# Masked attention, first pass: the mask added by VectorE with the maximum, instead of by TensorE ahead of the scores

**Profiler page.** The page is one execution under the profiler, slowest core; times in us unless marked ns, Lnnn a source line. Parts: engine busy times, 40 slices in busy tenths (PEclk is TensorE's granted clock), DMA queues, the critical chain, the costliest instruction groups (busy, mean ns, idle before and its releaser), DMA issues.

```text
span 1908.9 us, 34183 instructions
## 1 busy us (share of the span) xinstructions
PE 1700.3 (89%) x11916; PEld 1318.4 (69%) x11916; DVE 933.3 (49%) x2466; ACT 886.3 (46%) x1940; POOL 170.7 (9%) x188
## 2 busy tenths in 40 slices
PE   6999988999778999999997999978999579996998
PEld 4888865666556666666665999965666346665887
DVE  3422435555345555555554332235556345555675
ACT  3344424554436766666664444433555325543222
POOL 2100031111102000000000000030111100002000
PEclk9999989999889999999998999988999879997999
DMA  6000002111400000000000000001111011111000
GB/s 210 1 1 0 28 12 51 38 44 32 169 1 4 4 0 3 3 3 3 0 4 26 1 1 0 1 12 34 24 28 29 15 23 24 23 32 59 1 0 23
DMA packets 33512, 46.08 MB, mean 24 GB/s; under 512 B 5092, under 2 KB 29688, under 8 KB 31880
## 3 DMA queue, kind: packets, MB, share of 16 engines
q1 hardware_dynamic: 33416, 44.78, 8.1%
HBM read 30.73 MB, written 1.05 MB: 17 GB/s over the span
## 4 chain that ended last, share of the span: by engine, by line
PE 61%; ACT 15%; DVE 11%; issue 9%; POOL 2%; DMA 1%; ACTq 0%; SPq 0%; DVEq 0%; POOLq 0%
PE probs_ps L762 13%; ACT shared L2308 7%; PE scores L1496 5%; PE scores L750 4%; PE scores L752 4%; PE scores L751 4%; PE probs_ps L1460 4%; PE probs_ps L1463 4%; PE mixed L1476 4%; ACT attn_work L2331 3%; PE scores L1440 3%; PE scores L1442 3%; DVE shared L2247 2%; PE scores L2131 2%; PE misc L2171 2%
## 5 line engine op out<-in xcount | busy, mean ns | idle before, releaser
L762 PEld LDWEIGHTS probs_ps<-w_down,shared 128*128 128x128 f32 x2560 | 300.1, 192 | 8.5 <-issue 0.8
L762 PE MATMUL probs_ps<-w_down,shared 128*128 128x128 f32 x2560 | 302.0, 275 | 0.0
L1680 DVE TENSOR_REDUCE attn_neg_max<-scores 128x4 f32<-128x1024 f32 (+1 forms) x192 | 216.2, 1131 | 116.4 <-PE scores L1442 81.7
L938 DVE SCALAR_TENSOR_TENSOR x<-probs_ps,comb,x 128x128 f32 (+1 forms) x384 | 108.1, 344 | 287.2 <-PE probs_ps L762 285.3
L1055 ACT ACTIVATE shared<-scores,l_small 128x512 f32<-128x512 f32 x256 | 170.0, 691 | 161.7 <-PE scores L752 161.0
L1835 ACT ACTIVATE shared<-probs_ps 128x512 f32<-128x512 f32 (+1 forms) x384 | 195.6, 561 | 95.5 <-PE probs_ps L1463 91.7
L2308 ACT ACTIVATE shared<-scores,wide_neg_max 128x384 f32<-128x384 f32 x256 | 152.1, 594 | 151.6 <-DVE wide_neg_max L2236 125.8
L1463 PE MATMUL probs_ps<-attn_q,attn_k_own 128*128 128x256 f32 (+1 forms) x768 | 193.4, 362 | 0.0
L750 PE MATMUL scores<-attn_q,attn_k_own 128*128 128x512 f32 x384 | 162.0, 422 | 13.0 <-DVE attn_q L839 4.2
L2236 DVE TENSOR_REDUCE wide_neg_max<-scores 128x1 f32<-128x384 f32 x256 | 130.6, 552 | 75.1 <-PE scores L2133 74.5
L752 PE MATMUL scores<-attn_q,attn_k_own 128*128 128x512 f32 x384 | 154.8, 403 | 0.0
(11 more groups left out here) (249 smaller groups left out, 2656.4 us busy)
## 6 DMA issues: line engine op xcount, KB each, us to landing
attn_k_own<-attn_work SPq DMA_DIRECT2D x192, 64.0 KB, 2.0
w_up<-in_l_up SPq DMA_DIRECT2D x6, 1024.0 KB, 10.7
w_down<-in_l_down SPq DMA_DIRECT2D x4, 1024.0 KB, 13.0
attn_work<-in_l_mask SPq DMA_DIRECT2D x8, 512.0 KB, 4.0
attn_ctx<-in_ctx_t SPq DMA_DIRECT2D x24, 128.0 KB, 2.4
attn_w<-in_l_w SPq DMA_DIRECT2D x1, 2048.0 KB
xnt<-in_ctx_t SPq DMA_DIRECT2D x2, 512.0 KB, 6.1
y<-in_ctx_n SPq DMA_DIRECT2D x2, 512.0 KB, 7.1
```

Of the source, the lines that this page charges most:

```text
L762: ins = nc.tensor.matmul(k.probs_ps[:, e % 2, t * P:(t + 1) * P], k.shared[:, e % 2, f * CW + t * P:f * CW + (t + 1) * P], k.w_down[:, e, ...
L1680: nc.vector.tensor_reduce(self.m.neg_max[:, qt, :, g], scores, AX.X, ALU.max, negate=True).then_inc(self.scores_drained.sem, 1)
```

**Timings so far.**

| | before |
|---|---|
| time, median of 3 | 1912.61 us |
| profiled execution: its time, its span | 1910.7 us, 1908.9 us |
| TensorE matmul busy | 1700.3 us (89%) |
| VectorE busy | 933.3 us (49%) |
| ScalarE busy | 886.3 us (46%) |
| mask matmuls of the first pass (L1440), 256 | 102.5 us |
| score matmuls of the first pass (L1442), 256 | 139.0 us |
| maxima (L1680), 192, causal attention included | 216.2 us |

**Reference program.**

```python
scores = jnp.einsum('bhqd,bhkd->bhqk', Q, K) / scale
scores = jnp.where(mask[:, None, :, :] == 0, jnp.float32(-1000000000.0), scores)   # boolean: where(mask, -1e15, scores)
attn = jax.nn.softmax(scores, axis=-1)
out = jnp.einsum('bhqk,bhkd->bhqd', attn, V)
```

**Modification.** TensorE no longer writes the mask in the first pass: each pair of heads has the score matmul alone. VectorE, in place of one reduction over 128 x 4 x 256, runs four operations, one per head: add the mask tile to the scores, times -1, written back over the scores, with the running minimum from 2^120 to the accumulator output. That minimum is the negated maximum. The wait for the mask tile moves from TensorE to VectorE, and GpSimd may overwrite a mask tile when the maxima have drained instead of when the scores are full. The causal attention and all second passes stay.

```diff
@@ t_pass1
         if g == 0 and qt == 0:
             pe.wait_ge(*self.scores_drained(n))
-            if self.kind != "causal":
-                pe.wait_ge(*self.mask_q(b + 1))
...
         for pair in range(2):
             out = k.scores[:, 2 * slot + pair, :]
-            nc.tensor.matmul(out.rearrange("p (i s) -> p i s", i=2), k.ident_bf[:], self.masks(s, 0, qt),
-                             start=True, stop=False)
             ins = nc.tensor.matmul(out, self.m.q[:, s, g, qt * P:(qt + 1) * P],
                                    self.m.k_own[:, s, g, 2 * pair:2 * pair + 2, :].rearrange("p i s -> p (i s)"),
-                                   start=False, stop=True)
+                                   start=True, stop=True)
@@ v_max
-    def v_max(self, dve, use, g, qt):
+    def v_max(self, dve, b, s, use, g, qt):
         k, nc = self.k, self.k.nc
         n, slot = use
+        if g == 0 and qt == 0 and self.kind != "causal":
+            dve.wait_ge(*self.mask_q(b + 1))
         dve.wait_ge(*self.scores_full(n + 1))
+        if self.kind != "causal":
+            apart(dve, k)
+            scores = k.scores[:, 2 * slot:2 * slot + 2, :].rearrange("p a (i s) -> p (a i) s", i=2)
+            for i in range(GH):
+                ins = nc.vector.tensor_tensor_reduce(
+                    out=scores[:, i, :], in0=scores[:, i, :], in1=self.m.mask[:, s, 0, qt, :], scale=-1.0,
+                    scalar=2.0 ** 120, op0=ALU.add, op1=ALU.min, accum_out=self.m.neg_max[:, qt, i, g:g + 1])
+            ins.then_inc(self.scores_drained.sem, 1)
+            return
@@ gpsimd
-            self.g_masks(pool, b, b, self.scores_full(0), self.probs_full(0))
+            self.g_masks(pool, b, b, self.scores_drained(0), self.probs_full(0))
...
-                self.g_masks(pool, b + 2, s, self.scores_full(Step(b).scores), self.probs_full(16 * (b + 1)))
+                self.g_masks(pool, b + 2, s, self.scores_drained(Step(b).scores), self.probs_full(16 * (b + 1)))
```

More of the change, by code:

```diff
@@ L1757, in maxima @@
             if st.leads:
-                self.v_max(dve, st.maxima(g, qt), g, qt)
+                self.v_max(dve, b + 1, 1 - s, st.maxima(g, qt), g, qt)
         maxima(0, 0)
@@ L1808, in vector @@
             for qt in range(TPB):
-                self.v_max(dve, self.first_maxima(g, qt), g, qt)
+                self.v_max(dve, 0, 0, self.first_maxima(g, qt), g, qt)
         self.v_max_t(dve, 0, 3)
```

**Outcome.** New time over old: 0.9967, so close to no change.

The changed kernel takes 1904.38 us (median of 7 runs, 1902.67 to 1909.59) against 1912.61 us: a ratio of 0.9967, 95% interval 0.9957 to 0.9977. It is faster by 8 us, where 7 us slower was forecast.

What follows compares the result with a forecast made beforehand. TensorE was taken to set the pace, with VectorE's maxima tied into each step. Seven steps saving 3 us per layer against 6.4 lost at the start gave about +3.5 per layer, +7 in all: 1920 us, range 1888 to 1955.

Steps and rivals of the forecast that it cites:

- the price of one head on VectorE: In each masked maximum, one operation per head was estimated at 0.5 us, making 2.0 to 2.1 us per maximum against 1.23.
- extra 0.8 us: Added VectorE time claimed for each masked maximum, eight per step: +0.8 x 8 = 6.4 us of VectorE per step.
- The path ahead of the keys: Step front: first scores (0.8), six maxima at 2.05 and other work (2.3) end at 15.4 us, releasing ScalarE's split.
- The part behind: After the sixth maximum: split, keys, maximum, projection and the step's rest add 1.25 + 1.3 + 2.05 + 2 + 3.5 us.
- the sum: Step path through VectorE's maxima, key split and query projection: in all 25.5 us, 0.4 us saved per step.
- fast case: Masked attentions: accumulator costs next to nothing, a maximum takes 1.66 us, each step saves about 2.2 us, time 1890 us.
- VectorE's work in a step: VectorE's load per step was to rise from about 14 to over 20 us, against TensorE's 22.3.
- The first eight maxima: At each masked attention's start, with no second pass to hide in, they were to lose 8 x 0.8 = 6.4 us.

Runs made afterwards that it cites:

- VectorE's part alone: The changed kernel with TensorE's 256 mask matmuls put back without use, their output overwritten by the scores: 1924.78 us, ratio 1.0075 to the kernel before.
- TensorE's part alone: The changed kernel with VectorE's one reduction of before, the mask left out of the first-pass maximum and no mask matmuls there: 1887.03 us, ratio 0.9872 to before.

**Why the forecast was wrong.**

**The main cause of the outcome.** Two parts work against each other. Without the mask matmuls, and with the plain reduction of before, the kernel took 1887.0 us: 25.6 us less than 1912.6. With the four operations per maximum, and the matmuls put back without use, it took 1924.8 us: 12.2 us more. What TensorE saves outweighs what VectorE adds; the forecast had it the other way round. The two would add up to 13.4 us less, and together they gave 8.2 (1904.4): the missing 5 us are lost in the boolean attention, told below.

**The step that failed: the price of one head on VectorE.** It was put at 0.5 us, 2.0 to 2.1 us per maximum, because ScalarE's accumulator has a row of its own that holds back the next activation by about 0.1 us. VectorE's accumulator also has a row, 0.14 us, but it starts at the same time as the next head's operation. Heads follow each other by 0.38 us and a maximum takes 1.64 us, against 1.23 before, so half of the forecast's extra 0.8 us. The nearer likeness was at hand: VectorE's own four two-source operations over 256 elements, 0.39 us apart. The Trainium skill, VectorE: DVE Perf Modes, section "Two Vector instructions with no wait between them", says that an operation that also writes out its accumulator is two instructions; the trace agrees, with 512 rows of either kind.

**The path ahead of the keys was wrong as well.** The forecast let VectorE set the front of a step: six maxima, and then ScalarE's split of the keys could start, 15.4 us after the first scores. In an integer step the split starts at 14.5 us, and what released it is the key projection on TensorE; the sixth maximum had ended 1.7 us earlier. With the plain reduction put back the split starts at the same 14.5 us, though there the sixth maximum ends at 11.9. So this part belongs to TensorE: from the first scores to the key projection it shrank from 14.70 to 12.47 us as the mask matmuls went, and the longer maxima cost nothing in it. The part behind, where the two splits, a maximum and the query projection follow each other, grew by one maximum, 11.22 to 11.63 us, as the forecast had it; the four mask matmuls that lay there gave nothing back. In all a step went from 25.9 to 24.1 us. So the price alone does not mend the sum: with 1.64 us in the place of 2.05 its path gives 22.6 us a step where 24.1 was measured, because TensorE's way to the keys is the longer one. The forecast's fast case, about 2.2 us saved per step, came near the 1.8 measured. VectorE's work in a step, put at 14 us before and over 20 after, was 15.1 and 18.1 us.

**What the forecast did not have at all: the granted clock.** Its fast case, with a maximum of 1.66 us, came to 1890 us; the maximum is 1.64 us and the time 1904. In the boolean attention the split of the keys takes longer (1.93 us on ScalarE and 1.66 us on VectorE, four pieces each; the sum used the integer attention's 1.25 and 1.3). TensorE, with fewer matmuls ahead of it, waits 1.98 us for it instead of 1.53. Behind the wait its clock was at 1.2 instead of 2.4 GHz, for 3.4 or 6.8 us in each of six steps, 27 us in all; in one of 6.8 us the query projection took 3.78 us instead of 1.99. The seven boolean steps took 191.0 us, as before (190.8), while the integer ones fell from 177.2 to 167.1. With eight useless matmuls in that wait, the stretches at half clock were gone from the second step on, the boolean steps took 181.4 us, and the kernel 1896.3 us: about 8 us of the gain had gone into the clock. The same matmuls earlier in the step gave 1907.8 us.

Either part of the change alone brings such falls. With the plain reduction TensorE waited the same 1.98 us, and the clock fell in four of the seven steps, for 3.4 us each. With the longer maxima and the matmuls put back it waited 1.53 us for the split as before the change, and another 0.46 us for the seventh maximum, and the clock fell in three. A second loss comes with both parts together and was not taken apart: TensorE is early enough, and VectorE late enough, that TensorE waits 0.9 us per boolean step for the normalised x, which neither part alone shows in these steps.

The Trainium skill, TensorE: Matmul & The Clock Gate, section "HAM oscillation — how this bites in real kernels", tells of loops in which a wait in every turn lets the clock fall, so that each turn starts at the low clock. The trace agrees in most turns, six of seven. There the loop waits for a transfer; here it waits for VectorE.

**The first eight maxima** have no second pass beside them, and the forecast charged 6.4 us for them in each attention. The start of each attention grew by 4.0 us (integer) and 4.4 us (boolean). VectorE's part alone accounts for 1.9 and 2.2 us of it. TensorE's part alone lengthens the integer start too, by 2.4 us, and the boolean one by 0.3: with fewer matmuls the start spends longer at half clock (integer: 9 us before, 19 with TensorE's part alone, 24 with both). In the changed kernel the key and query projections there took 3.41 and 3.11 us in the integer start, against 1.97 each.

**What stays open.** What decides whether a given wait brings the clock down: the same 1.98 us went with a fall in six, four and three of seven steps of three kernels. The profiled execution of the changed kernel was its slowest, 1909.6 us, and the spread of its runs (1902.7 to 1909.6) is not explained: the mean granted clock was 0.949 in the fastest and in the slowest. A filler in the starts was not tried.

**What to carry to other kernels.**

Work taken from TensorE in a stage that it paces can be worth less than its time on the chain: what is left waits on the next chain, and the wait can bring the clock down, which slows the work that stays. Look in the profile for the waits that the removal will lengthen, and read the granted clock by step, not the mean. Price an operation by rows of the same engine rather than by a likeness to another one. And ask of each part of a step which engine ends last there: longer maxima cost nothing where TensorE was later anyway, and their full 0.41 us where the next matmul waited for them.

**What was not expected of the hardware.**

- VectorE's row for reading the accumulator (0.14 us) starts with the next operation and adds no time that the trace shows: four operations of 128 x 256 from PSUM to PSUM with accumulators follow each other by 0.38 us, as fast as plain two-source operations (0.39).
- Eight matmuls of no use in each boolean step made the kernel faster, 1904.4 to 1896.3 us; with them in the wait the clock stayed at 2.4 GHz.
- The same wait for the keys, 10.3 us in five steps, went with a falling clock in six of seven steps of the changed kernel and in three of seven with eight more matmuls earlier in the step.
- With all of TensorE's matmuls in place and the same 1.53 us wait for the keys, the clock still fell in three of seven steps once the maxima took 1.64 instead of 1.23 us.
